# A selective-scan kernel: TensorE's projection, delta and addition pieces at other steps of a tile

**Trace summary.** The page is one execution under the profiler, slowest core; times in us unless marked ns, Lnnn a source line. Parts: engine busy times, 40 slices in busy tenths (PEclk is TensorE's granted clock), DMA queues, the critical chain, the costliest instruction groups (busy, mean ns, idle before and its releaser), DMA issues.

```text
span 12401.7 us, 104817 instructions
## 1 busy us (share of the span) xinstructions
PE 10175.0 (82%) x25904; PEld 3697.1 (30%) x25904; DVE 11360.7 (92%) x7742; ACT 5529.7 (45%) x7011; POOL 9685.0 (78%) x4292
## 2 busy tenths in 40 slices
PE   6888878888788888888878888888887888878887
PEld 2222232222322233222332223322233222322223
DVE  7999889998899988999789997899978999799997
ACT  3444444444444444444444444444444444444443
POOL 4999649996599955999559995699946999479994
PEclk8999989999899998999989999899998999989998
DMA  3666436664366643666446663466634666346663
GB/s 108 197 199 198 143 107 197 197 199 137 112 198 200 198 128 121 198 199 199 121 129 197 197 198 116 136 198 198 198 108 143 198 198 198 99 153 198 199 198 89
DMA packets 587171, 2078.45 MB, mean 168 GB/s; under 512 B 86861, under 2 KB 87405, under 8 KB 583335
## 3 DMA queue, kind: packets, MB, share of 16 engines
q1 hardware_dynamic: 586502, 2071.12, 55.6%
HBM read 2041.42 MB, written 29.36 MB: 167 GB/s over the span
## 4 chain that ended last, share of the span: by engine, by line
POOL 54%; issue 21%; PE 13%; DVE 9%; ACT 2%; POOLq 0%; DMA 0%; DVEq 0%; SPq 0%; ACTq 0%
POOL work L1394 38%; POOL work L1404 11%; DVE work L1194 4%; POOL both L1378 4%; PE ps L528 3%; PE ps L602 1%; PE ps L673 1%; DVE ps L1127 1%; PE ps L737 1%; DVE ps L1176 1%; PE ps L523 1%; PE ps L656 1%; PE ps L662 1%; PE ps L657 1%; PE ps L663 1%
## 5 line engine op out<-in xcount | busy, mean ns | idle before, releaser
L1394 POOL TENSOR_TENSOR work<-work 128x1024 f32<-128x1024 f32 x3072 | 7166.4, 2356 | 712.4 <-DVE work L1194 709.4
L600 PE MATMUL ps<-work,ident 128*128 128x512 f32 x8192 | 4023.6, 626 | 0.0
L1194 DVE TENSOR_TENSOR_SCAN work<-work,carry,ps 128x1024 f32<-128x1024 f32 x1728 | 3953.7, 2328 | 0.0
L587 PE MATMUL ps<-stack,sel_b 96*128 96x512 bf16 x4608 | 1495.1, 409 | 1883.6 <-DVE work L1194 1852.3
L883 ACT ACTIVATE work<-both,a_neg 128x1024 f32<-128x1024 f32 x2304 | 2576.8, 1142 | 1033.8 <-DVE work L1194 1003.4
L1176 DVE TENSOR_TENSOR ps<-both,ps 128x1024 f32<-128x1024 f32 x2304 | 2713.3, 1214 | 166.9 <-PE ps L587 152.9
L878 ACT ACTIVATE ps<-both,a_neg 128x1024 f32<-128x1024 f32 x768 | 858.8, 1118 | 3947.8 <-DVE work L1194 3947.2
L600 PEld LDWEIGHTS ps<-work,ident 128*128 128x128 f32 x8192 | 1654.8, 202 | 1637.7 <-issue 1406.5
L602 PE MATMUL ps<-work,fold 128*64 128x512 f32 x4096 | 2008.0, 631 | 0.0
L1404 POOL TENSOR_TENSOR work<-both,work 128x1024 f32<-128x1024 f32 x768 | 1805.8, 2351 | 10.2 <-issue 9.2
L587 PEld LDWEIGHTS ps<-stack,sel_b 96*128 96x128 bf16 x4608 | 284.0, 99 | 3696.0 <-DVE work L1194 3444.0
(11 more groups left out here) (158 smaller groups left out, 7242.7 us busy)
## 6 DMA issues: line engine op xcount, KB each, us to landing
work<-bc SPq DMA_DIRECT2D x2560, 512.0 KB, 4.2
work<-bc SPq DMA_DIRECT2D x2560, 256.0 KB, 4.8
bc<-proj SPq DMA_DIRECT2D x128, 128.0 KB, 3.5
both<-in_x SPq DMA_DIRECT2D x8, 1536.0 KB, 9.5
work<-in_x SPq DMA_DIRECT2D x8, 1536.0 KB, 6.3
out<-y SPq DMA_DIRECT2D x8, 1536.0 KB, 5.1
y<-in_conv_w SPq DMA_DIRECT2D x1, 864.0 KB
sel_b<-in_sel_b SPq DMA_DIRECT2D x1, 576.0 KB
```

The lines of the kernel that those rows point to most:

```text
L587: m = pe.matmul(bank(2 * x_pair(u) + q), sel_b[:, u, :], stack[0:96, tile.s % 2, q * T:(q + 1) * T], start=True, stop=True)
L600: m = pe.matmul(bank(YB + q), ident[:, :], p, start=(u == 0), stop=(u == U0 - 1))
L1194: dve.tensor_tensor_scan(scan_order(h[:, u % HR, :], tile.k), scan_order(decay, tile.k), scan_order(new, tile.k), 0.0 if tile.first else c ...
L1394: pool.tensor_tensor(c_, h[:, u % HR, :], c_, ALU.mult).then_inc(p_done, 1)
```

**Starting point.**

- median of 3 runs: 12411.17 us (12405.62 to 12420.23)
- profiled execution, its own time: 12403.48 us
- its span: 12401.7 us
- TensorE (PE) busy: 10175.0 us, 82%
- VectorE (DVE) busy: 11360.7 us, 92%
- ScalarE (ACT) busy: 5529.7 us, 45%
- GpSimd (POOL) busy: 9685.0 us, 78%
- mean granted TensorE clock: 0.921 of full speed

**Reference program.**

```python
x_dbl = jnp.einsum('bkdl,kcd->bkcl', xs, x_proj_w)
dts = x_dbl[:, :, :DT_RANK]
Bs = x_dbl[:, :, DT_RANK:DT_RANK + D_STATE]
Cs = x_dbl[:, :, DT_RANK + D_STATE:]
dts = jnp.einsum('bkrl,kdr->bkdl', dts, dt_proj_w)
delta = jax.nn.softplus(dts + dt_proj_b[None, :, :, None])

def step(h, inp):
    ul, dl, Bl, Cl = inp
    dA = jnp.exp(dl[..., None] * A)
    h = dA * h + (dl * ul)[..., None] * Bl[:, :, None, :]
    y = jnp.einsum('bkdn,bkn->bkd', h, Cl)
    return (h, y)
...
y = (y1 + y2 + y3 + y4).transpose(0, 2, 1).reshape(B, H, W, D_INNER)
```

**Patch.** Piece 0 of the projection moves from step 1 to step 0, piece 2 from step 4 to step 3 (behind piece 1), and pieces 1 and 3 stay. The second delta half moves from step 17 to step 16. The second addition of the first half of the channels moves from step 9 to step 8.

```diff
                         if nxt is not None:
-                            if v in (1, 3, 4, 5):
-                                project(b, nxt, ((0, None, 1, 2, 3)[v - 1],))
+                            if v in (0, 3, 5):
+                                project(b, nxt, ((0,), (1, 2), (3,))[v // 2])
                             if v == 11:
                                 project_dt(b, nxt, 0)
-                            if v == 17:
+                            if v == 16:
                                 project_dt(b, nxt, 1)
-                        if v in (7, 9):
-                            earlier_y(tile, 0, (v - 7) // 2)
+                        if v in (7, 8):
+                            earlier_y(tile, 0, v - 7)
                         if v in (21, 22):
                             earlier_y(tile, 1, v - 21)
```

**Estimate beforehand.** VectorE was taken to set the scan's pace, at about 80 us a tile. Terms 0.8 + 0.4 - 0.9 gave about 0.3 us a tile, some 30 us over 120 tiles, so 12,380 us, range 12,320 to 12,425 us.

**Effect.** The kernel needs nearly the same time, 0.23% more.

The changed kernel takes 12441.08 us (median of 10 runs, 12435.76 to 12443.34) against 12411.45 us for the kernel before (10 runs). The ratio is 1.0023, with a 95% interval of 1.0013 to 1.0033: a slowdown of 30 us. The profiled execution spans 12438.2 us, and the mean granted clock went from 0.921 to 0.909.

What follows compares the result with a forecast made beforehand.

Steps and rivals of the forecast that it cites:

- The waits of VectorE for unit 20's input: At VectorE's product of unit 20, waits averaging 0.8 us a tile should nearly vanish with the delta half at step 16.
- The wait for GpSimd's state of unit 21: One unit after unit 20, VectorE's wait for line 1404 should grow from 0.4 to 0.9 us a tile.
- Net: Over the scan, 0.8 + 0.4 - 0.9, about 0.3 us a tile gained, some 30 us over 120 tiles.
- Moving the projection pieces and the additions: In the scan's tiles, these moves should do nothing, as VectorE had no gap behind them in the tiles read.
- The other side: Fuller steps 3 and 16 lower the clock; an input 0.5 us later a tile, near 12,450 us; slower by over 0.2%: 0.11.

**Why the prediction was wrong.**

The scan of an image goes in 16 tiles of 24 units. For a unit VectorE forms a product (line 1176) from an input that TensorE made (line 587), and scans it (line 1194). Step v of TensorE is its work from the end of unit v's scan on. Times between two starts are sums over the run's 128 tiles.

The main cause of the 30 us is the second delta half's move from step 17 to step 16 of a tile. Done alone it cost 26 us (12437.01 us against 12411.15); the rest of the change alone cost 7.6 us, within its uncertainty. The move gave VectorE 112.6 us at the place that it was expected to, and lost them again at two others: 70.5 us in waits for GpSimd, and 56.1 us in waits for TensorE at the start of the next tile.

- The waits of VectorE for unit 20's input, 0.8 us a tile, nearly vanish. This was right: 0.8 us times 120 is 96 us, and the time between the products of units 19 and 20 fell by 112.6 us.
- The wait for GpSimd's state of unit 21 takes most of it back, as 0.4 us a tile become 0.9. This was right in mechanism and nearly in size: 60 us forecast, 70.5 us measured. That it is GpSimd was shown by forming delta times x of the next tile behind that state and not ahead of it: the time between the scans of units 20 and 21 fell by 121 us, and the changed kernel came down to 12296.90 us. Without the change the same edit gave 12341.47 us, so the change gains 45 us once GpSimd is out of the way.
- Net, about 0.3 us a tile, some 30 us faster. This is the step that failed. The sum held two terms, -96 and +60; measured they were -112.6 and +70.5, which is as good as forecast. It left out, and so put at nothing, the wait for the input of the next tile's unit 1, though the trace of before showed such waits of 0.16 to 0.35 us in five of the tiles that I read. It rose by 56.1 us, and the sum of small changes at all other places by 19.4 us: 33.4 us more in all, with 30 us measured.
- Why that wait grew: before, TensorE was still behind in step 18 and worked into step 19 (busy for 0.71 of it). With the delta half done earlier it was busy for 0.55 of step 19 and 0.22 of step 20, and step 20 had become longer, because VectorE now stood waiting for GpSimd in it. The clock then fell to 1.2 GHz at step 20 in 89 of the 112 tiles inside the images, against 13 before (and in step 21 in 10 against 50), and step 21, with three half sums, an addition and an input, ran at that clock for 0.79 of its length, against 0.43. The input of unit 1 comes right behind it. The thin steps do most of this without the longer step 20: with GpSimd's wait gone the products of units 0 and 1 were still 198.9 us apart. With eight redundant matmuls put into step 20 the clock fell there in 23 tiles, the wait at unit 1 went back (221.1 to 159.5 us between the two products, 165.0 before), and the time went from 12441 to 12384 us. The redundant work has no other use and by itself only delays TensorE, so the clock is shown to be the cause of this term. With the term gone the kernel stood 27 us below the kernel before, near the 30 us that were forecast. The same matmuls weren't put into the kernel before, so it isn't shown what they gain there.
- Moving the projection pieces and the additions does nothing: right within what can be measured, as these moves alone gave 12418.73 us, ratio 1.0006 (0.9997 to 1.0016). The trace shows that they do a little both ways: the products of units 14 and 8 started 12.4 and 7.3 us later over the run, those of units 4 and 7 6.1 and 2.6 us earlier. The clock fell in step 10 in 66 tiles, where it had not fallen before.
- The other side: the fuller steps 3 and 16 bring the clock down at a worse place, an input is late by 0.5 us a tile, and the time ends near 12,450 us. The size was nearly right: 56.1 us is 0.47 us a tile. (0.5 us a tile added to 12,380 us gives 12,440 us.) The cause was not: no fuller step brought the clock down for this input; the emptied steps 19 and 20 did.

The 19.4 us at the other places weren't isolated. Of them 13.4 us stand at six positions: rises at four that follow steps of low clock or the waits above (6.7 us ahead of the product of unit 8, 4.4 us ahead of that of unit 14, 7.2 us between those of units 22 and 23, and 3.4 us between those of units 11 and 12), and falls at two, between the products of units 3 and 4 (6.1 us) and of units 6 and 7 (2.3 us).

**What to carry to other kernels.**

When an in-order TensorE stands close behind the engine that sets the pace, taking work out of one stretch is no free gain: ask how thin the stretch behind it becomes, whether the clock falls there, and which input is made right after it. A wait that ends may uncover the next one a few microseconds on, so price the pair together; here taking away TensorE's wait paid only once a later loss was gone too, GpSimd's wait (45 us) or the low clock (27 us, with redundant matmuls). Totals by line hide this, while start-to-start times by position in the tile show each term with its sign.

**What the runs showed of the hardware.**

TensorE's clock fell to 1.2 GHz after stretches in which the engine was never idle for long in one piece: in the tile shown it was idle for 0.97 us, worked for 0.6 us, and the clock fell 1.4 us into the next idle time, which lasted 2.37 us. Its cost depended on where it lay. With only the projection pieces and the additions moved, low clock took 1256 us of the 112 tiles in place of 1065 us, and the time rose by 7.6 us, which can't be told from nothing; with only the delta half moved it took 1198 us, and the time rose by 26 us. More work on TensorE can make a kernel faster: eight more matmuls a tile, some 1,000 in the run, took 57 us off it.

What I had also not expected is that a change to GpSimd's order alone moves TensorE's clock: with only GpSimd's product moved, the clock fell at step 17 in 59 tiles in place of 73, and the time between the products of units 19 and 20 shrank by 34 us with nothing changed on TensorE. What links the two wasn't tested.
